# Token mix of a fused attention and FFN block: two heads per matmul, bias openers, residual before the product, quotient in halves

**Trace summary.** The page is one execution under the profiler, slowest core; times in us unless marked ns, Lnnn a source line. Parts: engine busy times, 40 slices in busy tenths (PEclk is TensorE's granted clock), DMA queues, the critical chain, the costliest instruction groups (busy, mean ns, idle before and its releaser), DMA issues.

```text
span 1223.7 us, 16778 instructions
## 1 busy us (share of the span) xinstructions
PE 1033.1 (84%) x5668; PEld 747.0 (61%) x5668; DVE 749.9 (61%) x1605; ACT 450.2 (37%) x651; POOL 242.5 (20%) x262
## 2 busy tenths in 40 slices
PE   5446689879898899988998798988999888998798
PEld 4211278627785387735886277754877367862687
DVE  4456365874668556674658746685467846497343
ACT  1234412472234622454124722345224531337211
POOL 4248220041200402022200412013020313004000
PEclk9667899999999989989899999999899999999899
DMA  5395205402082102702054020812027020621100
GB/s 144 129 232 161 40 5 158 85 10 58 0 207 43 38 19 68 172 10 44 14 161 80 10 57 7 214 30 40 18 78 163 10 52 5 183 60 28 27 1 13
DMA packets 96963, 87.87 MB, mean 72 GB/s; under 512 B 67282, under 2 KB 85075, under 8 KB 95091
## 3 DMA queue, kind: packets, MB, share of 16 engines
q1 hardware_dynamic: 96524, 86.24, 28.6%
q0 software_dynamic: 384, 1.05, 0.3%
HBM read 60.35 MB, written 26.92 MB: 71 GB/s over the span
## 4 chain that ended last, share of the span: by engine, by line
PE 33%; issue 24%; DVE 19%; DMA 9%; SPq 5%; ACT 5%; POOL 4%; POOLq 0%; DVEq 0%; ACTq 0%
PE S L954 9%; DMA k_st<-d_parts 6%; PE S L975 5%; SPq L603 4%; DVE maxima L1266 4%; PE S L885 4%; PE S L868 4%; DVE S L1287 3%; PE S L780 3%; PE S L820 3%; ACT scratch L1076 3%; PE S L696 2%; DMA txt_row<-in_L_txt_W_E,txt_idx 1%; DVE res L1420 1%; DVE hT L1408 1%
## 5 line engine op out<-in xcount | busy, mean ns | idle before, releaser
L1539 POOL TENSOR_TENSOR bands<-scratch,one 64x432 f32<-64x432 f32 x128 | 119.2, 931 | 516.0 <-ACT scratch L1076 510.4
L1115 ACT ACTIVATE silu<-S 128x384 f32<-128x384 f32 x128 | 62.9, 491 | 373.8 <-PE S L954 306.6
L975 PE MATMUL S<-w_d,hT 128*128 128x256 f32 x768 | 185.7, 386 | 1.5 <-DVE hT L1408 0.7
L1266 DVE TENSOR_REDUCE maxima<-S 128x2 f32<-128x768 f32 x192 | 174.1, 949 | 18.2 <-PE S L828 16.5
L1287 DVE TENSOR_TENSOR S<-S,bands 64x144 f32<-64x144 f32 x384 | 154.4, 402 | 44.9 <-PE S L868 34.1
L1076 ACT ACTIVATE scratch<-S 128x768 f32<-128x768 f32 x192 | 155.4, 811 | 60.3 <-DVE S L1287 46.4
L975 PEld LDWEIGHTS S<-w_d,hT 128*128 128x128 f32 x768 | 144.0, 192 | 22.9 <-issue 2.3
L820 PE MATMUL S<-k_st,q_st 128*128 128x384 bf16 x384 | 107.6, 336 | 46.8 <-DMA k_st<-d_parts 28.7
L1408 DVE TENSOR_TENSOR hT<-silu,S 128x384 f32<-128x384 f32 x128 | 70.6, 552 | 103.5 <-PE S L954 96.9
L868 PE MATMUL S<-q_st,k_st 128*128 128x384 bf16 x384 | 98.4, 357 | 39.0 <-ACT scratch L1076 37.7
L868 PEld LDWEIGHTS S<-q_st,k_st 128*128 128x128 bf16 x384 | 25.7, 99 | 130.6 <-ACT scratch L1076 97.8
(11 more groups left out here) (167 smaller groups left out, 1482.0 us busy)
## 6 DMA issues: line engine op xcount, KB each, us to landing
bands<-d_band_s SPq DMA_DIRECT2D x16, 864.0 KB, 9.0
scratch<-d_band_t SPq DMA_DIRECT2D x8, 1632.0 KB, 8.5
d_parts<-scratch SPq DMA_DIRECT2D x48, 192.0 KB, 1.9
q_st<-d_parts SPq DMA_DIRECT2D x48, 192.0 KB
k_st<-d_parts SPq DMA_DIRECT2D x48, 192.0 KB
d_band_w<-bands SPq DMA_DIRECT2D x32, 240.0 KB, 3.8
out<-scratch SPq DMA_DIRECT2D x8, 384.0 KB, 2.6
x_in<-in_x SPq DMA_DIRECT2D x8, 256.0 KB, 3.5
```

The costliest lines, as they stand in the source:

```text
L975: mm = pe.matmul(D[:, i // 2, (i % 2) * E:(i % 2 + 1) * E], hT[:, (FT * e + m) % 3, i * P:(i + 1) * P], w_d[:, e, m, :], start=(m == 0), s ...
L1266: dve.tensor_reduce(dst, S[:, c0:c0 + 2, PAD:PAD + T], AX, ALU.max).then_inc(max_done.sem, 1)
L1539: nc.gpsimd.tensor_tensor(bands[rows, :, :, 2 * pair:2 * pair + 2].rearrange("p i w h -> p h i w"), win, one[rows].unsqueeze(2).unsqueeze( ...
```

**Timings so far.**

| | us |
|---|---|
| median of 3 runs | 1216.16 |
| lowest, highest | 1214.71, 1226.27 |
| the profiled execution, its span | 1225.52, 1223.7 |
| TensorE matmul busy | 1033.1 (84%) |
| TensorE weight loads busy | 747.0 (61%) |
| VectorE busy | 749.9 (61%) |
| ScalarE busy | 450.2 (37%) |
| GpSimd busy | 242.5 (20%) |

**Task.**

```python
# B, F, L, H, D = 8, 64, 256, 4, 64   x: [B, F, L, H]
def proj(w, b):
    y = jnp.einsum('nclh,dc->ndlh', x, w) + b[None, :, None, None]
    return _flatten(y)                       # [B, L, H*D]
q, k, v = proj(Wq_w, Wq_b), proj(Wk_w, Wk_b), proj(Wv_w, Wv_b)
ew = jnp.exp(w_bias * local_mask)            # [L, L]
ek = jnp.exp(k)
num = jnp.einsum('ts,nsd->ntd', ew, ek * v)
den = jnp.einsum('ts,nsd->ntd', ew, ek)
y = jax.nn.sigmoid(q) * num / den
h = y @ out_w + out_b + _flatten(x)
h = layernorm(h) * ln_g + ln_b
...
h = concatenate([h, 16 * W_E[x_txt]], axis=1)     # 256 + 128 rows
h = h + attention(_layernorm(h))
h = h + experts(_layernorm(h))
```

**Patch.** x is loaded twice: on partitions 0 to 63 as it lies, on 64 to 127 shifted by one element, so that at an even head the upper half holds the next head. The K/V and q weights become two diagonal blocks over 128 rows, so that one matmul serves two heads. The K, V and output biases are split in three bfloat16 parts on three partitions, and a bfloat16 matmul of ones with them opens each bank of the K/V projection and of the output; the bias of q goes into the exponential of ScalarE. In the output, the opener and the residual (an identity of 128 rows, two heads at once) stand ahead of the wait for the quotient, and the product by out_w follows half by half, as the quotient is formed in two halves of 256 columns. At the start the loads and the clearing of buffers come in another order.

```diff
@@ -125,9 +127,11 @@
         ident_b = sb("ident_b", [P, P], BF16)
         head_of_rel = sb("head_of_rel", [P, AH])
         earlier = sb("earlier", [P, NE, NE])
-        wkv = sb("wkv", [P, 2 * F])
-        wq_t = sb("wq_t", [P, F])
-        resid = sb("resid", [P, H, F])
+        wkv = sb("wkv", [P, 2, 2 * F])
+        wq_t = sb("wq_t", [P, 2, F])
+        neg_bq = sb("neg_bq", [P, 1])
+        ones_b = sb("ones_b", [P, P], BF16)
+        bias_b = sb("bias_b", [P, 2 * F + E], BF16)
         ew_t = sb("ew_t", [P, IT, L])
         out_w = sb("out_w", [P, KT, E])
         ln_g = sb("ln_g", [P, E])
...
@@ -524,11 +529,21 @@
                             sp.wait_ge(rows_ordered, 3 * 16)
                         sp.dma_start(dst, src).then_inc(loaded[g], 16)
 
+            def mix_weights():
+                for dst, src in ((wkv[0:F, 0, 0:F], a["tok_wk_t"]), (wkv[0:F, 0, F:2 * F], a["tok_wv_t"]),
+                                 (wkv[F:P, 1, 0:F], a["tok_wk_t"]), (wkv[F:P, 1, F:2 * F], a["tok_wv_t"]),
+                                 (wq_t[0:F, 0], a["tok_wq_t"]), (wq_t[F:P, 1], a["tok_wq_t"])):
+                    sp.dma_start(dst, src).then_inc(mix_w_loaded, 16)
+
             def bias_rows():
-                sp.wait_ge(rows_zero, 4)
-                for dst, src in ((wkv[F:F + 1, 0:F], a["L0_tok_Wk_b"]), (wkv[F:F + 1, F:2 * F], a["L0_tok_Wv_b"]),
-                                 (wq_t[F:F + 1, :], a["L0_tok_Wq_b"])):
-                    sp.dma_start(dst, src.unsqueeze(0)).then_inc(bias_loaded, 16)
+                for dst, src in ((bias_f[:, 0:F], a["L0_tok_Wk_b"]), (bias_f[:, F:2 * F], a["L0_tok_Wv_b"]),
+                                 (bias_f[:, 2 * F:], a["L0_tok_out_b"])):
+                    sp.dma_start(dst, src.partition_broadcast(P)).then_inc(bias_loaded, 16)
+
+            def bias_columns():
+                with nc.allow_non_contiguous_dma(reason="a small bias column, once"):
+                    for rows in (slice(0, F), slice(F, P)):
+                        sp.dma_start(neg_bq[rows], a["L0_tok_Wq_b"].unsqueeze(1)).then_inc(bq_loaded, 16)
 
             def order_rows():
                 with nc.allow_non_contiguous_dma(reason="small bias and embedding columns, once"):
...
@@ -538,7 +553,11 @@
                     sp.dma_start(d_emb, a["L0_attn_emb_rel_k"].rearrange("o j d -> d (o j)")).then_inc(rows_ordered, 16)
 
             def load_x(b):
-                sp.dma_start(x_in[0:F, :, :], a["x"][b]).then_inc(x_loaded.sem, 16)
+
+                flat = x_in[:].rearrange("c l h -> c (l h)")
+                sp.dma_start(flat[0:F], a["x"][b].rearrange("c l h -> c (l h)")).then_inc(x_loaded.sem, 16)
+                sp.dma_start(flat[F:P, 0:L * H - 1], a["x"][b].rearrange("c l h -> c (l h)")[:, 1:]
+                             ).then_inc(x_loaded.sem, 16)
                 sp.dma_start(txt_idx[:], a["txt_t"][b]).then_inc(idx_loaded.sem, 16)
 
             def fetch(b):
...
@@ -550,9 +569,11 @@
             def mix_in(b):
 
                 if not later(b):
+                    load(0)
                     load_x(b)
-                    load(0)
+                    mix_weights()
                     bias_rows()
+                    bias_columns()
                     load(1)
                     order_rows()
                     load(2)
...
@@ -706,20 +727,25 @@
 
             def mix_in(b):
                 if not later(b):
-                    pe.wait_ge(ones_ready, 1)
-                    pe.wait_ge(bias_loaded, N_BIAS_ROWS * 16)
+                    pe.wait_ge(blocks_zero, N_ZERO_BLOCKS)
+                    pe.wait_ge(bias_ready, 5)
                     pe.wait_ge(ew_ready, 1)
-                pe.wait_ge(x_loaded.sem, x_loaded.at(b, 1))
+                    pe.wait_ge(mix_w_loaded, 6 * 16)
+                pe.wait_ge(x_loaded.sem, x_loaded.at(b, 2))
 
                 for i in range(IT):
-                    for h in range(H):
-                        mm = pe.matmul(S[:, i, h * P:(h + 1) * P], x_in[:, i * P:(i + 1) * P, h],
-                                       wkv[:], start=True, stop=True)
+                    pe.matmul(S[:, i].rearrange("p (h c) -> p h c", h=H), ones_b[:],
+                              bias_b[:, 0:2 * F].unsqueeze(1).broadcast_to([P, H, 2 * F]),
+                              start=True, stop=False, skip_group_check=True)
+                    for m in range(H // 2):
+                        mm = pe.matmul(S[:, i, m * 2 * P:(m + 1) * 2 * P], x_in[:, i * P:(i + 1) * P, 2 * m],
+                                       wkv[:].rearrange("p h c -> p (h c)"),
+                                       start=False, stop=(m == H // 2 - 1), skip_group_check=True)
                     mm.then_inc(mix_pe.sem, 1)
 
-                for h in range(H):
-                    mm = pe.matmul(S[F * (h % 2):F * (h % 2) + F, 2, (h // 2) * L:(h // 2 + 1) * L],
-                                   wq_t[:], x_in[:, :, h], start=True, stop=True)
+                for m in range(H // 2):
+                    mm = pe.matmul(S[:, 2, m * L:(m + 1) * L], wq_t[:].rearrange("p h c -> p (h c)"),
+                                   x_in[:, :, 2 * m], start=True, stop=True)
                 mm.then_inc(mix_pe.sem, 1)
 
             def mix_sums(b):
...
@@ -744,17 +770,21 @@
 
                 if not later(b):
                     pe.wait_ge(loaded[1], 16 * N_LOADS[1])
-                    pe.wait_ge(resid_ready, H)
-                pe.wait_ge(mix_dve.sem, mix_dve.at(b, 5))
+                pe.matmul(S[:, 1].rearrange("p (i e) -> p i e", i=IT), ones_b[:],
+                          bias_b[:, 2 * F:].unsqueeze(1).broadcast_to([P, IT, E]),
+                          start=True, stop=False, skip_group_check=True)
                 for i in range(IT):
-                    for k in range(KT):
-                        pe.matmul(S[:, 1, i * E:(i + 1) * E], y_t[:, k, i * P:(i + 1) * P], out_w[:, k, :],
-                                  start=(k == 0), stop=False, skip_group_check=True)
-                    for h in range(H):
-                        mm = pe.matmul(S[:, 1, i * E + h * F:i * E + (h + 1) * F],
-                                       x_in[:, i * P:(i + 1) * P, h], resid[:, h, :],
-                                       start=False, stop=(h == H - 1), skip_group_check=True)
-                    mm.then_inc(mix_pe.sem, 1)
+                    for m in range(H // 2):
+                        pe.matmul(S[:, 1, i * E + m * P:i * E + (m + 1) * P],
+                                  x_in[:, i * P:(i + 1) * P, 2 * m], ident[:],
+                                  start=False, stop=False, skip_group_check=True)
+                for k in range(KT):
+                    pe.wait_ge(mix_dve.sem, mix_dve.at(b, 5 + 3 * k))
+                    for i in range(IT):
+                        mm = pe.matmul(S[:, 1, i * E:(i + 1) * E], y_t[:, k, i * P:(i + 1) * P], out_w[:, k, :],
+                                       start=False, stop=(k == KT - 1), skip_group_check=True)
+                        if k == KT - 1:
+                            mm.then_inc(mix_pe.sem, 1)
 
             def turned(src, ready, steps, done, b, bank=0):
 
...
@@ -1002,9 +1034,11 @@
                     nc.scalar.activation(ek[:, i].rearrange("p (h d) -> p h d", h=H),
                                          S[:, i].rearrange("p (h c) -> p h c", h=H)[:, :, 0:F],
                                          ACT.Exp).then_inc(mix_act.sem, 1)
+                if not later(b):
+                    act.wait_ge(bq_negated, 1)
                 act.wait_ge(mix_pe.sem, mix_pe.at(b, 3))
                 nc.scalar.activation(eq, S[:, 2].rearrange("p (m t) -> p m t", m=KT), ACT.Exp,
-                                     scale=-1.0).then_inc(mix_act.sem, 1)
+                                     bias=neg_bq[:], scale=-1.0).then_inc(mix_act.sem, 1)
 
             def prepare(b):
                 act.wait_ge(loaded[2], 16 * N_LOADS[2])
...
@@ -1123,11 +1157,11 @@
         @block.vector
         def _(dve):
 
-            for part in (wkv, wq_t, resid, x_in):
-                dve.memset(part[F:P], 0.0).then_inc(rows_zero, 1)
-            dve.wait_ge(rows_zero, 4)
-            dve.memset(x_in[F:F + 1], 1.0).then_inc(ones_ready, 1)
-            dve.memset(bands[:], 0.0).then_inc(zero_ready, 1)
+            for part in (wkv, wq_t):
+                dve.memset(part[0:F, 1], 0.0).then_inc(blocks_zero, 1)
+                dve.memset(part[F:P, 0], 0.0).then_inc(blocks_zero, 1)
+            dve.memset(ones_b[:], 1.0).then_inc(bias_ready, 1)
+            dve.memset(bias_b[:], 0.0).then_inc(bias_ready, 1)
 
             dve.memset(spare[:, 2:3], 0.0).then_inc(stored.sem, 16)
             dve.memset(spare[:, 3:4], 0.0).then_inc(acc_done.sem, 1)
...
@@ -1138,8 +1172,19 @@
             dve.tensor_tensor(zone(0, IT, L), zone(0, IT, L), zone(1024, IT, L), ALU.mult
                               ).then_inc(wb_masked, 1)
 
-            for h in range(H):
```

(64 more changed lines are left out.)

**Forecast.** TensorE was taken to set the pace in the token mix. Seven middle batches at 3.4 us give 24 us and the first batch 6, so 30 us from 1216 makes 1186 us, range 1177 to 1198.

**Outcome.** The kernel now needs 1.0% less time.

The changed kernel takes 1207.99 us (median of 18 runs, 1196.27 to 1483.85), the kernel before 1216.66 us in 18 runs beside it; by these medians that is 8.7 us less. The ratio, which leaves out the runs that count as slow (of the change those of 1214.75, 1217.06 and 1483.85 us, the last at a granted clock of 0.647), is 0.990, 95% interval 0.988 to 0.993, or 12 us less. So the gain is 9 to 12 us, where 30 were forecast. The profiled execution of the change took 1214.75 us with a span of 1212.9 us, and the one of before 1225.52 us; both lie above the median of their kernel. So totals are compared by medians and ratios, and stages by the traces.

What follows compares the result with a forecast made beforehand.

Steps and rivals of the forecast that it cites:

- the longer start: First batch: more loads, the bias split and a later clearing of PSUM take some time; no separate size given.
- the shorter projections: First batch: two heads per matmul shorten the projections and give some time; no separate size given there.
- VectorE's wait for the output: First batch: VectorE's 6.57 us idle for product and residual falls to about 1.2 us, minus 5.4.
- 3.4 us per batch: Seven middle batches: token mix worth about 1.2 us plus output about 2.2 us in each, 24 us together.
- The first part of the term: Middle mix, K/V and q projections: 5.8 us become about 3.5, but VectorE's normalisation limits the gain to about 1.2 us.
- the q projection of the mix: Middle mix: 8 instructions in 2.01 us become 4 at 0.24 to 0.25 us each, 1.0 us.
- The output part: Middle mix: residual halved, minus 2.1 us; opener adds 0.3; halves remove a 0.4 us wait; worth about 2.2 us.
- the order hides little: Middle mix output: moving the residual ahead of the quotient hides little, as TensorE was busy up to the quotient.
- I expect this to be kept: Middle batches: statistics, second norm and projections follow in a chain, so the 3.4 us each should last.
- The rival of the forecast: Openers and doubled x load stall TensorE, key transfer ends at its old time, longer start shows: 1219 us; within 1% 0.05.

Runs made afterwards that it cites:

- second pair of traces: The kernel before and the changed kernel, both unchanged, each traced a second time on the same chip; 1215.25 and 1214.16 us.

**Why the prediction was right in its direction and wrong in its size.**

The forecast was 1186 us: 24 us less in seven middle batches and 6 us less in the first. Measured were 1207.99 us, 9 to 12 us less than before.

**The main cause: the first batch lost most of what the middle batches gained, as TensorE's first projection waited for bias copies that GpSimd's memsets held up.** The forecast gave the first batch 6 us of gain; in the trace its statistics come 12.4 us later (43.16 against 30.73), a miss of 18 us. The step that failed is the longer start. The forecast named "the bias split" in it, set no price on it, and took the whole start for less than the shorter projections would give. The first projection starts at 27.98 instead of 11.18 us, 16.8 us later. Of this, 10.5 us are two copies of the split that take 5.77 and 5.44 us instead of 0.36 and 0.35, while GpSimd clears the key and query stacks. The rest is the wait for bias loads that land at 14.9 us and the split's own 2.6 us. With GpSimd's clearing held back the copies took 0.36 and 0.34 us, and the first projection came at 17.45 us. With products by ones in place of the copies, and the clearing left where it was, it came at 18.49 us, and the kernel took 0.986 of the time of before. With the bias loads and VectorE's clearing of the bands put early too, it came at 13.16 us, the first statistics 3.1 us ahead of before, and the kernel took 0.983.

The other terms of the first batch: VectorE's wait for the output fell from 6.57 to 1.22 us, as forecast. The shorter projections gave nothing there: the K/V part took 4.2 us against 4.0 before, at a granted clock of 1.00 in both, where a middle batch needs 2.3 against 3.7. Why is not shown. From the first projection to the statistics the batch is 4.4 us shorter, 15.2 against 19.6.

The Trainium skill, "SBUF — State Buffer", section "Who interferes with whom", states this rule: a copy or cast of VectorE in a mode that uses both ports and a GpSimd instruction shut each other out for a whole instruction, while a product with two inputs contends only with a GpSimd instruction that reads SBUF. The traces agree: 5.77 us for the held copy, 0.55 us for the product beside a memset, 0.86 for a product that began beside a product of GpSimd. In which mode the copies ran is not seen in them.

**The middle batches: right mechanism, near the right size at full clock, but not all of it kept.** The term was 3.4 us per batch. At full clock (granted 1.00) the mix stage falls from 18.7 to 15.6 us, 3.1 us. The first part of the term was right at its bound: 1.1 us measured for 1.2, as VectorE's normalisation sets the next work of TensorE. Its sum was wrong: the q projection of the mix, forecast to fall from 2.0 to 1.0 us, takes 1.97 us with half as many instructions. That costs nothing only because the next work waits for VectorE, which is luck. The output part gave 2.0 us for the forecast 2.2: its rows were read where the granted clock was 0.52 (0.83 over the stage) and the part took 7.2 us. At full clock it takes 5.5 us, a run of the residual's weight loads 1.94 us instead of 2.16, and halving them saves less. That the order hides little was right: residual and opener put behind the quotient again lengthen a middle mix stage by 0.7 us, though the first batch by 3.8 us.

**"I expect this to be kept" failed in part.** Between the attention's first query projection and its first score a middle batch loses 0.3 to 0.7 us of the 3.1 again: 28.23 us before and 28.54 after in the first pair of traces, 28.12 and 28.86 in the second. In one batch the last key transfer took 10.58 us to land where it took 9.96, and a reload of 1,632 KB issued ahead of it 9.1 to 9.7 us in the median of every trace of the change and its variants where it took 8.3 to 8.5 before. The cause stays open. Loading the shifted x for the first batch alone left the stretch at 28.4 to 28.6 us, 30.3 in one batch, and putting the tiles back on a multiple of 64 bytes left it at 28.5 to 28.9. Another 0.4 us went between the first score and the next mix, 78.1 against 78.5 us in the second pair of traces, where two batches of the change had a granted clock of 0.98 and those of before 0.99. So the mean period fell by 1.9 us there. The forecast's 24 us do come out against its own trace of before, 995.7 against 971.7 us from the first statistics to the last. But three of the mixes in that trace ran at a granted clock of 0.83; against the second trace of before, 985.1 us, it is 13.4 us.

**The sum.** In the second pair of traces 13.4 us gained in the middle batches and 12.1 lost at the start leave 1.3, and the two executions differ by 1.1 us (1215.25 and 1214.16). The gain of 9 to 12 us over 18 runs is more, and the traces show two things that vary. One is the loss at the start. Of five traces with the start of the change, four had two copies held and the first projection at 27.64 to 27.98 us; they took 1211.31 to 1219.41 us, the longest with the residual behind the quotient. In the fifth, with the shifted x loaded once, one copy alone was held, for 2.77 us; the first projection came at 19.98 us, and it took 1205.82 us. The other is the time of the seven middle batches: with products in place of the copies it was 20 us under the second trace of before, with the whole start put early 19. That these two spread the 18 runs was not seen in each of them. The rival of the forecast, in which the middle batches gain nothing as the key transfer ends at its old time, came about in small part only, by the 0.3 to 0.7 us.

**What to carry to other kernels.**

Price every new instruction on the way to the first projection from a row of its form and from what other engines run beside it: a copy of 0.36 us became 5.8 us behind GpSimd's memsets, and a product of two inputs did not. Before a term is multiplied by the number of stages, look at the granted clock of the stretch it is read from, as 20.4 us at 0.83 was 18.7 us at full clock. A stage that is shorter by 3.1 us is worth that only if the transfers behind it land as much sooner; here 0.3 to 0.7 us of it were lost to them.

**What was not expected of the hardware.**

- A VectorE copy of one row, 384 elements, took 5.44 us behind a GpSimd memset of 2 rows by 6,144 elements that took 5.31 us. A VectorE memset of 2.94 us ran unhindered beside a GpSimd memset.
- Eight instructions of the mix's q projection with 64 weight columns took 2.01 us, 0.25 each; four with 128 weight columns and the same 256 moved columns took 1.97 us, 0.49 each. The narrow ones, which wrote to the two halves of the partitions in turn, seem to have overlapped in pairs (inferred from these times), so joining two heads saved nothing there. In the K/V projection, where each instruction has its own load of 128x128 weights, 16 instructions at 0.24 us became 8 of twice the columns at 0.27 us.
